# Routing steps of batch 0 placed between the attention units of batch 1, in one block

## The chip, the cores and the metric

One NeuronCore of a Trainium2 chip runs the whole program. It has a matmul engine (PE, or TensorE), a vector engine (DVE), an activation engine (ACT), a general-purpose engine (POOL), and a queue engine (SP) that issues most DMAs. Engines run their own instruction streams in order and meet by semaphores. The metric is the device time of one execution in microseconds (us), lower is better.

## The reference

The computation is a chain of four layers over x of shape (2, 1024, 256), which is 2 batches of 1024 tokens:

```
c  = cond(x)                       # gates, scans, projections, a layer norm
x1 = x + attn(c) @ Wproj + bproj   # per head: K = exp(-r * |k_i - q_j|^2), out = K v, 16 heads of 16
h  = cond2(x1, profile_ids)        # z = relu(x1 Wd + bd); y = x1 + z Wu + bu; layer norm, gain, bias
out = x1 + ffn(h)                  # router: softmax over 8 experts, top 2, capacity 512 rows per expert,
                                   # in token order; two matmuls with gelu; weighted scatter add; bias
```

The place of a token in its expert's 512 rows depends on the counts of all tokens before it, batch 0 first.

## The kernel before

The program is four blocks one after the other. A block ends with a barrier of all engines.

**Block A** computes `cond` and q, k and v for both batches. q and k are written to DRAM (`q_parts`, `k_parts`, 1 MB a piece) with their norms (`norm_parts`); v stays in SBUF as `vals`. Near its end SP writes a strip of ones into the operands of head group 0 (`place_ones`, four DMAs), loads that group's operands back (`load_operands`, 16 DMAs) and copies its values (`load_values`, `vg`). SP then waits for the last stores.

**Block B** is attention. Sixteen heads of two batches make NG = 8 groups of 4 heads; groups 0 to 3 are batch 0. A group is 32 units, so there are 256 units: unit n has two score matmuls on PE into one of three two-bank PSUM buffers `scores`, one exponential of 128 x 1024 on ACT into `probs`, and after every second unit PE multiplies four heads' `probs` with their values into `acc` (the function `values`). PE runs three units ahead of ACT with the scores. `acc` has two banks, one for each half of a group; DVE copies a finished half into `ost` (L701), and SP stores it to `oT` (`store_group`, L616) after the operand loads of the group after next. Each group also loads a value copy `vg`. Expert weights (`raw`) are loaded along the way, and POOL prepares `xr` (x + bias) and `xbu` (x + both biases).

**Block C** is routing, in CH = 4 chunks of 512 tokens, each through seven stages on two-bank buffers of `ps_c`: `proj` (attention output times Wproj; DVE adds `xr` and `xbu`), `t1` (transposes), `z` (down projection, relu), `y` (up projection; DVE: sum and layer norm, function `norm`), `t2` (transposes), `lg` (router logits; DVE: `choose`), `pre` (prefix counts; DVE: `slots`). Chunks are staggered by `LAG`. POOL then scales the rows (`rows`, L834 and L836) and scatters them to `slot_rows` with two indirect DMAs per tile of 128 tokens, eight a chunk (L848). ACT makes copies, relu, part of the norm and the expert 0 weights (L990, L991). The last thing is to load expert 0's rows, `load_rows`.

**Block D** is the experts, started by `turn(0)`, the transposes of expert 0's rows (L1259).

## Time and profile before

| what | value |
|---|---|
| median of 3 runs | 712.09 us (711.26 to 716.07) |
| the profiled execution's own time | 715.14 us |
| its span, first to last instruction | 713.4 us |
| mean granted PE clock | 0.929 |
| busy: PE, ACT, DVE, POOL | 613.9, 441.3, 276.1, 144.7 us |

The span is 1.7 us below that execution's own time. Busy time is a sum over blocks with different limits. The page's 40 slices of 17.8 us show it: PE is at 9 tenths or more from slice 9 to slice 21 with ACT at 9 too, then both fall (PE 8, 8, 6, 5, 5, 0) in slices 22 to 27 while DVE rises to 8, and the granted clock goes down to 5 tenths; from slice 29 on PE is full again.

### The profile page before, as it was taken

The page shows a single profiled execution, that of the slowest core. Times are in us where ns is not written, and L with a number is a line of the kernel's source. Part 1 is how long each engine was busy: PE and PEld are TensorE (multiplying, and loading weights), DVE is VectorE, ACT ScalarE, POOL GpSimd, SP SyncE. Part 2 cuts the span into 40 slices and gives each one's busy share as a digit, 9 for nine tenths or more (in the row PEclk, how much of TensorE's full clock was granted, in tenths as well). Part 3 has the DMA queues.
Part 4 walks back from the last instruction along what each step waited for, and adds up shares of the span by engine and source line. Part 5 has one row for each costly group of instructions (what it writes and reads, how often), then busy time and mean ns, then how long its engine had stood idle before and what let it go on. Part 6 is the DMA issues. An engine that isn't in the chain of part 4 may idle for free. (4 is left out here: it accounts for less than half of the span.)

```text
span 713.4 us, 8550 instructions
## 1 busy us (share of the span) xinstructions
PE 613.9 (86%) x3168; PEld 343.0 (48%) x3168; DVE 276.1 (39%) x609; ACT 441.3 (62%) x566; POOL 144.7 (20%) x126
## 2 busy tenths in 40 slices
PE   4999889929999999999999886550399999999992
PEld 1444565412222222222222475440288888888881
DVE  3299856510000000000000168884055656556531
ACT  2244344418999999999999532110176766777641
POOL 5300000000037000000000123677303213321333
PEclk9999999977999999999999997655599999999997
DMA  8250005787395583855800110101586444642222
GB/s 276 93 177 0 1 0 215 156 243 114 76 230 77 123 144 69 157 73 113 125 16 1 46 59 31 60 23 45 164 169 164 145 132 93 179 134 45 30 31 29
DMA packets 44155, 72.39 MB, mean 101 GB/s; under 512 B 6733, under 2 KB 32497, under 8 KB 44114
## 3 DMA queue, kind: packets, MB, share of 16 engines
q1 hardware_dynamic: 34434, 57.96, 33.7%
q0 software_dynamic: 9680, 13.89, 10.1%
q8 instruction: 25, 0.41, 0.3%
q14 instruction: 16, 0.13, 0.1%
HBM read 42.49 MB, written 26.35 MB: 96 GB/s over the span
## 5 line engine op out<-in xcount | busy, mean ns | idle before, releaser
L710 ACT ACTIVATE probs<-scores 128x1024 f32<-128x1024 f32 x256 | 235.0, 1566 | 16.9 <-PE scores L723 16.9
L731 PE MATMUL acc<-probs,vg 128*32 128x512 f32 x1024 | 137.7, 610 | 0.8 <-ACT probs L710 0.8
L701 DVE COPY ost<-acc 128x512 f32<-128x512 f32 x16 | 11.1, 692 | 240.4 <-PE acc L731 240.4
L1277 PE MATMUL ps_h<-xp,w1p 128*128 128x512 f32 x384 | 99.7, 400 | 2.4 <-DVE xp L1149 2.4
L1286 PE MATMUL ps_y<-w2p,hp 128*128 128x512 f32 x256 | 92.8, 397 | 0.8 <-DVE hp L1169 0.8
L1138 POOL DMA_INDIRECT out_rows<-ye,tok x32 | 52.2, 1631 | 145.0 <-DVE ye L1182 137.7
L1277 PEld LDWEIGHTS ps_h<-xp,w1p 128*128 128x128 f32 x384 | 69.5, 191 | 17.1 <-DVE xp L1149 2.8
L1169 DVE TENSOR_TENSOR hp<-stage,hp 128x512 fp32r<-128x512 f32 x64 | 44.3, 693 | 78.7 <-ACT hp L1218 78.5
L1288 PE MATMUL ps_y<-w2p,hp 128*128 128x256 f32 x256 | 72.1, 282 | 0.0
L723 PE MATMUL scores<-group_operands 52*128 52x512 f32 x256 | 59.1, 508 | 14.4 <-PEq L232 14.0
L1212 ACT ACTIVATE stage<-ps_h 128x512 f32<-128x512 f32 x64 | 38.2, 596 | 51.3 <-PE ps_h L1277 51.3
L723 PEld LDWEIGHTS scores<-group_operands 52*128 52x128 f32 x256 | 24.3, 190 | 81.6 <-ACT probs L710 67.0
L723 PE MATMUL scores<-ka,qa 52*128 52x512 f32 x256 | 58.5, 496 | 0.0
L723 PEld LDWEIGHTS scores<-ka,qa 52*128 52x128 f32 x256 | 23.8, 183 | 67.6 <-ACT probs L710 67.6
L1286 PEld LDWEIGHTS ps_y<-w2p,hp 128*128 128x128 f32 x256 | 48.2, 188 | 12.6 <-DVE hp L1169 1.1
L1288 PEld LDWEIGHTS ps_y<-w2p,hp 128*128 128x128 f32 x256 | 48.2, 188 | 2.3
L665 POOL TENSOR_TENSOR xr<-xr,rows_sb 128x1024 f32<-128x1024 f32 x4 | 9.4, 2379 | 172.2 <-DMA xr<-in_x 172.2
L1218 ACT ACTIVATE hp<-stage 128x512 fp32r<-128x512 f32 x64 | 40.5, 632 | 6.0 <-ACT stage L1212 0.7
L848 POOL DMA_INDIRECT slot_rows<-drow,sloti x32 | 34.4, 1074 | 21.8 <-DVE sloti L939 13.3
L731 PEld LDWEIGHTS acc<-probs,vg 128*32 128x32 f32 x1024 | 20.3, 109 | 33.9 <-issue 31.2
L816 POOL MEMSET before<- 128x128 f32 x1 | 0.2, 205 | 172.8 <-POOLq L658 172.8
L1259 PE MATMUL ps_t<-ident,xin 128*128 128x128 f32 x64 | 9.2, 292 | 25.3 <-DMA xin<-slot_rows 25.3
(171 smaller groups left out, 739.4 us busy)
## 6 DMA issues: line engine op xcount, KB each, us to landing
raw<-in_w SPq DMA_DIRECT2D x16, 1024.0 KB, 7.6
slot_rows<-xin POOLq DMA_DIRECT2D x8, 520.0 KB, 7.4
xin<-slot_rows SPq DMA_DIRECT2D x8, 520.0 KB, 4.0
q_parts<-xT_sb SPq DMA_DIRECT2D x4, 1024.0 KB, 4.3
k_parts<-somaT SPq DMA_DIRECT2D x4, 1024.0 KB, 9.4
group_operands<-q_parts SPq DMA_DIRECT2D x24, 128.0 KB
group_operands<-k_parts SPq DMA_DIRECT2D x24, 128.0 KB
qa<-q_parts SPq DMA_DIRECT2D x24, 128.0 KB
```

Of the source, the lines that this page charges most:

```text
L701: v.tensor_copy(ost[grp % 2][:, 512 * half:512 * half + 512], acc[:, half, :]).then_inc(evac, 1)
L710: nc.scalar.activation(probs[:, t2 % 3, 2 * pair:2 * pair + 2, :].rearrange("p a t -> p (a t)"), sc[n % 3][:, :], ACT.Exp).then_inc(exped, 1)
L723: last = nc.tensor.matmul(sc[n % 3][:, 512 * a:512 * a + 512], qa[i][64 * a:64 * a + KQ, pair, t * P:(t + 1) * P], ka[i][64 * a:64 * a + K ...
L731: last = nc.tensor.matmul(acc[32 * h:32 * h + 32, half, :], vg[grp % 2][:, t, HD * h:HD * h + 32], probs[:, t2 % 3, h, :], start=(t == 0), ...
L848: pool.indirect_dma_start(g.slots_dram, bass.IndirectOffsetOnAxis(ap=sloti[:, k, t:t + 1], axis=0), drow[:, t, :], None, bounds_check=NE * ...
L1138: pool.indirect_dma_start(g.out, bass.IndirectOffsetOnAxis(ap=tok[i][:, t:t + 1], axis=0), ye[i][:, t, :], None, bounds_check=NROWS - 1, o ...
L1169: v.tensor_tensor(hp[:, 1, f, :], stage[:, n % 4, :], hp[:, 0, f, :].bitcast(F32), ALU.subtract).then_inc(hlo, 1)
L1212: a(stage[:, n % 4, :], ps_h[:, n % 2, :], ACT.Gelu_apprx_tanh).then_inc(gel, 1)
L1218: a(hp[:, 0, f, :], stage[:, n % 4, :], ACT.Copy).then_inc(hhi, 1)
L1277: last = nc.tensor.matmul(ps_h[:, n % 2, :], w1p[e % 2][:, u, k, f * P:(f + 1) * P], xp[e % 2][:, w, k * CAP:(k + 1) * CAP], start=(m == 0 ...
L1286: nc.tensor.matmul(ps_y[:, t, :], hp[:, 0, f, t * P:(t + 1) * P], both, start=(f == 0), stop=(f == FT - 1), skip_group_check=True)
L1288: return nc.tensor.matmul(ps_y[:, t, 0:E], hp[:, 1, f, t * P:(t + 1) * P], w2p[i][:, f, 0, :], start=False, stop=(f == FT - 1), skip_group ...
```

## The change

Blocks B and C become one block, `block_bc`, and no barrier stands between them. The seven stages work on single PSUM banks: `proj`, `t1`, `y` and `t2` become two steps each. PSUM is one tensor of eight banks: six for the three score buffers, one (`ACC`) for the attention output in place of two, and one (`SIDE`) for routing steps. PE therefore waits before each of the 16 pieces (half groups) for the copy of the piece before it.

The table `AT` gives each routing step of chunks 0 and 1 (batch 0) a unit: chunk 0 from unit 144 to 188, chunk 1 from unit 192 to 236, always an even unit. PE issues the step behind the scores of unit n + 3. DVE does that step's work in the same order, and a piece's copy at units with n % 16 == 1. For these two chunks DVE does all of the evacuations and the norm; ACT does only one small exponential a chunk. The other two chunks (`late`) come after the attention on all eight banks. The bias sum moves from a POOL pass ahead of routing to `with_up_bias` per chunk, into one buffer `xu`. POOL does the two late `rows` before the two late dispatches.

The value copies `vg` are gone; PE reads `vals`. Operand buffers of both parities are now allocated for the whole program, the ones of both are placed early in block A, and block A's SP waits at its end for the last norm stores too. The operands' memory later holds expert 0's converted weights. Expert 0's raw weights load after groups 1 and 2; expert 1's share memory with `probs`, and load after the last unit.

```diff
-        early = right_side(until_c, "group0_operands", [P, 2, PAIRS, T], F32R)
...
-        g.vg0 = right_side(until_c, "vg0", [P, BT, VW])
...
+        operands = right_side(top, "operands", [P, 2, 2, PAIRS, T], F32R)
...
+        words = operands[:, :, :, :, :].rearrange("p i k c t -> p (i k c t)")
+        g.w1p0 = words[:, 0:2 * CT * FF].rearrange("p (u k f) -> p u k f", u=2, k=CT)
+        g.w2p0 = words[:, 2 * CT * FF:2 * CT * FF + 2 * FT * E].rearrange("p (f u n) -> p f u n", f=FT, u=2)
...
+        later = probs[:, :, :, :].rearrange("p b h t -> p (b h t)")
+        g.raw1 = [sbuf(top, "raw1_0", [P, CT, FF]), later[:, 0:CT * FF].rearrange("p (k f) -> p k f", k=CT)]
+        g.raw2 = [sbuf(top, "raw2_0", [P, FT, E]),
+                  later[:, CT * FF:CT * FF + FT * E].rearrange("p (k n) -> p k n", k=FT)]
...
+            sp.wait_ge(filled, 1)
+            for i in range(2):
+                place_ones(sp, g, i)
...
-                    place_ones(sp, g, 0, g.qa0, g.ka0)
...
-                    sp.wait_ge(val_ok, 2)
-                    load_values(sp, g, 0, g.vg0[:, :, :], g.loaded[0])
             for i in range(4):
                 sp.wait_ge(stored[i], 16 * B)
+            sp.wait_ge(nstored, 16 * 4 * B)
...
+    ps = s.enter_context(nc.psum_tensor("ps_bc", [P, 8, T // 2], F32))
+    sc = [ps[:, 2 * i:2 * i + 2, :].rearrange("p a t -> p (a t)") for i in range(3)]
+    ACC, SIDE = 6, 7
...
+    EARLY = CH // 2
+    AT = {("proj", 0): 0, ("proj", 1): 4, ("t1", 0): 8, ("t1", 1): 10, ("z", 0): 14, ("y", 0): 18, ("y", 1): 20,
+          ("t2", 0): 30, ("t2", 1): 32, ("lg", 0): 36, ("pre", 0): 44}
+    SOFT_AT = 41
+    first_unit = lambda c: 144 + 48 * c
+    side = {first_unit(c) + at: (st, c, j) for c in range(EARLY) for (st, j), at in AT.items()}
+    two = lambda st, c: [(st, c, 0), (st, c, 1)]
+    one = lambda st, c: [(st, c, 0)]
+    c2, c3 = EARLY, EARLY + 1
+    late = (two("proj", c2) + two("proj", c3) + two("t1", c2) + one("z", c2) + two("t1", c3) + two("y", c2) + one("z", c3)
+            + two("y", c3) + two("t2", c2) + one("lg", c2) + two("t2", c3) + one("pre", c2) + one("lg", c3) + one("pre", c3))
+    order = [side[n] for n in sorted(side)] + late
     step = {o: i for i, o in enumerate(order)}
-    buf = lambda o: ps[:, step[o] % 4]
+    bank_of = {o: (SIDE if o[1] < EARLY else (SIDE + late.index(o)) % 8) for o in order}
...
+            for grp in range(NG):
+                if grp + 2 < NG:
+                    sp.wait_ge(pv, 2 * BT * (grp + 1))
+                    load_operands(sp, g, grp + 2, loaded[grp % 2])
+                if grp in (1, 2):
+                    load_expert_half(sp, g, 0, grp - 1)
+                if grp in (5, 6):
+                    store_x1(sp, grp - 5)
+                store_group(sp, grp)
+            sp.wait_ge(pv, UNITS // PAIRS)
+            for second in range(2):
+                load_expert_half(sp, g, 1, second)
...
+            def with_up_bias(c):
+
+                pool.wait_ge(x1_ok, 2 * (c + 1))
+                if c:
+                    pool.wait_ge(y_ok, 2 * c)
+                p.tensor_tensor(xu[:, :, :], xr[:, tl(c), :], rowp[:, c * TC // BT, 0:1, :].to_broadcast([P, TC, E]),
+                                ALU.add).then_inc(xu_ok, 1)
...
+            for c in range(EARLY):
+                with_up_bias(c)
+                rows(c)
+                dispatch(c)
+            for c in range(EARLY, CH):
+                with_up_bias(c)
+            for c in range(EARLY, CH):
+                rows(c)
+            for c in range(EARLY, CH):
+                dispatch(c)
...
+            for n in range(UNITS):
+                if n % PIECE == 1 and n > PIECE:
+                    evacuate(n // PIECE - 1)
+                if n in side:
+                    st, c, j = side[n]
...
+            evacuate(2 * NG - 1)
+            for c in range(EARLY, CH):
+                for j in range(2):
+                    x1(c, j)
+            for c in range(EARLY, CH):
+                for j in range(2):
+                    summed(c, j)
+                norm(c)
+            for c in range(EARLY, CH):
+                choose(c)
+                slots(c)
...
+                for c in range(EARLY):
+                    if n == first_unit(c) + SOFT_AT:
+                        soft(c)
...
+                if t == 0 and t2:
+                    pe.wait_ge(evac, t2 // BT)
...
+                if n in side:
+                    routing(side[n])
+                if n % PAIRS == PAIRS - 1:
+                    values(n // PAIRS)
+            pe.wait_ge(evac, 2 * NG)
+            for o in late:
+                routing(o)
```

Where the instructions stand. First PE at unit 144, the first routing step of batch 0. In the rows of before, PE meets `proj` only behind the last values product (`ps_c` is routing's PSUM, `acc` the attention's):

```order
L723 MATMUL scores<-ka,qa 128x512 x2
L731 MATMUL acc<-probs,vg 32x512 x8
L658 UNCONDITIONAL_BRANCH
L1001 UNCONDITIONAL_BRANCH
L1028 MATMUL ps_c<-wproj_sb,oT 128x256 x8
L1011 MATMUL ps_c<-ident,xr 128x128 x8
L1028 MATMUL ps_c<-wproj_sb,oT 128x256 x8
L1037 MATMUL ps_c<-x1T,wd 128x512 x2
L1011 MATMUL ps_c<-ident,xr 128x128 x8
L1043 MATMUL ps_c<-wu,zT 128x256 x4
```

In the rows of the change, PE around units 144 to 152 (L1013 scores, L1023 values, L1051 `proj`, L1036 `t1`; all PSUM is `ps_bc`):

```order
L1013 MATMUL ps_bc<-operands 128x512 x2
L1051 MATMUL ps_bc<-wproj_sb,oT 128x256 x4
L1013 MATMUL ps_bc<-operands 128x512 x2
L1023 MATMUL ps_bc<-probs,vals 32x512 x4
L1013 MATMUL ps_bc<-operands 128x512 x4
L1023 MATMUL ps_bc<-probs,vals 32x512 x4
L1013 MATMUL ps_bc<-operands 128x512 x2
L1051 MATMUL ps_bc<-wproj_sb,oT 128x256 x4
L1013 MATMUL ps_bc<-operands 128x512 x2
L1023 MATMUL ps_bc<-probs,vals 32x512 x4
```

What moved: half a `proj` now stands between two score steps, and every values product behind it waits for it on PE.

Second, DVE over chunk 0. Before, its 16 copies of the attention output stand together and routing follows:

```order
L701 COPY ost<-acc 128x512 x16
L658 UNCONDITIONAL_BRANCH
L853 UNCONDITIONAL_BRANCH
L868 TENSOR_TENSOR xr<-ps_c,xr 128x1024
L869 TENSOR_TENSOR xbu<-ps_c,xbu 128x1024
```

Of the change (L811 is the copy, L817 the sum of `proj`, L825 and L834 the evacuations of `t1` and `z`, L843 the sum of `y`):

```order
L811 COPY ost<-ps_bc 128x512 x8
L817 TENSOR_TENSOR xr<-ps_bc,xr 128x512
L811 COPY ost<-ps_bc 128x512
L817 TENSOR_TENSOR xr<-ps_bc,xr 128x512
L825 COPY x1T<-ps_bc 128x512 x2
L834 TENSOR_SCALAR zT<-ps_bc,bd 128x512
L811 COPY ost<-ps_bc 128x512
L843 TENSOR_TENSOR y<-ps_bc,xu 128x512 x2
```

What moved: the ninth copy stands behind the sum of the first half `proj`, and the later ones between routing steps.

Third, PE behind the attention, the late chunks (L1061 `z`, L1067 `y`, L1036 `t1` and `t2`, L1078 `lg`):

```order
L1023 MATMUL ps_bc<-probs,vals 32x512 x8
L1051 MATMUL ps_bc<-wproj_sb,oT 128x256 x16
L1036 MATMUL ps_bc<-ident,xr 128x128 x8
L1061 MATMUL ps_bc<-x1T,wd 128x512 x2
L1036 MATMUL ps_bc<-ident,xr 128x128 x8
L1067 MATMUL ps_bc<-wu,zT 128x256 x4
L1061 MATMUL ps_bc<-x1T,wd 128x512 x2
L1067 MATMUL ps_bc<-wu,zT 128x256 x4
L1036 MATMUL ps_bc<-ident,y 128x128 x8
L1078 MATMUL ps_bc<-wr,xfT 128x8 x8
```

What moved: two chunks instead of four are left there, both `proj` first, and the first of them needs the attention output of the very last group.

## Rows read from the trace of the kernel before

**Rows 1.** Windows by stage: span, then busy us (instructions) of engines, PEclk, DMA, GB/s

```profile
0.00:160.30 160.30, 130.82 (x416) 68.53 (x416) 94.26 (x155) 57.52 (x55) 16.10 (x23) 0.96 0.42 129
160.30:398.60 238.30, 236.84 (x1536) 68.47 (x1536) 10.37 (x15) 234.98 (x256) 18.72 (x8) 0.98 0.55 99
398.60:508.80 110.20, 57.16 (x256) 46.44 (x257) 67.49 (x247) 20.98 (x30) 55.56 (x63) 0.71 0.15 49
```

**Rows 2.** Timeline early in attention: start us, us, engine, line, operation, tiles, count

```profile
170.06 0.73 PE L723 MATMUL scores<-group_operands 52*128 52x512 f32 x4
171.72 0.73 PE L723 MATMUL scores<-group_operands 52*128 52x512 f32 x4
...
175.11 0.91 PE L723 MATMUL scores<-group_operands 52*128 52x512 f32 x4
...
176.95 0.91 PE L723 MATMUL scores<-group_operands 52*128 52x512 f32 x4
```

**Rows 3.** Timeline, end of attention and the steps of routing on PE

```profile
397.45 1.06 PE L731 MATMUL acc<-probs,vg 128*32 128x512 f32 x8 [0.84 <-ACT probs L710]
398.64 0.69 DVE L701 COPY ost<-acc 128x512 f32<-128x512 f32 x1 [13.62 <-PE acc L731]
...
399.91 5.38 PE L1028 MATMUL ps_c<-wproj_sb,oT 128*128 128x256 f32 x16 [1.40 <-PEq L658]
...
406.61 1.09 PE L1011 MATMUL ps_c<-ident,xr 128*128 128x128 f32 x8 [1.32 <-DVE xr L868]
...
407.53 3.62 PE L1028 MATMUL ps_c<-wproj_sb,oT 128*128 128x256 f32 x16
...
410.99 1.88 PE L1037 MATMUL ps_c<-x1T,wd 128*128 128x512 f32 x4
...
424.45 1.92 PE L1043 MATMUL ps_c<-wu,zT 128*128 128x256 f32 x8
...
426.20 1.85 PE L1053 MATMUL ps_c<-wr,xfT 128*128 128x8 f32 x16
```

**Rows 4.** Issue and landing of oT stores: behind group 5, then behind group 7

```profile
340.25 1.24 SPq L599 DMA_DIRECT2D qa<-q_parts  x3
...
L616 SPq DMA_DIRECT2D oT<-ost x4: 591/594/1501, 347.4 to 350.2; - x4
...
DMA to landing us min/median/max: 7.4/7.8/8.1
...
DMA to landing us min/median/max: 2.3/2.3/2.4
```

**Rows 5.** Timeline, norm and choose of chunks 0 and 1

```profile
415.75 1.23 DVE L877 TENSOR_TENSOR y<-ps_c,xbu 128x1024 f32<-128x1024 f32 x1 [2.20 <-PE ps_c L1043]
...
422.67 1.07 PE L1011 MATMUL ps_c<-ident,y 128*128 128x128 f32 x8 [1.79 <-ACT y L972]
...
432.63 0.18 DVE L898 COPY lg<-ps_c 128x32 f32<-128x32 f32 x1
...
433.27 2.39 POOL L834 TENSOR_TENSOR drow<-y,rowp 128x1024 f32<-128x1024 f32 x1 [5.77 <-ACT y L972]
433.36 2.32 DVE L904 TENSOR_TENSOR dl<-mx 128x4 f32<-128x4 f32 x1
...
443.49 0.17 DVE L939 TENSOR_TENSOR sloti<-slotf,over 128x8 uint32<-128x8 f32 x1
```

**Rows 6.** Timeline, slots of chunk 2, and the first transposes of block D

```profile
479.79 0.17 DVE L939 TENSOR_TENSOR sloti<-slotf,over 128x8 uint32<-128x8 f32 x1
...
508.80 1.97 PE L1259 MATMUL ps_t<-ident,xin 128*128 128x128 f32 x8 [25.29 <-DMA xin<-slot_rows]
```

**Rows 7.** End of block A: SP's issues, and the landing of the last k stores

```profile
130.85 3.60 SPq L590 DMA_DIRECT2D group_operands<-ones_f  x4
...
L254 SPq DMA_DIRECT2D k_parts<-somaT x2: 512/631/750, 142.8 to 143.3; - x2
...
DMA to landing us min/median/max: 14.3/15.4/16.5
```

More of the change, by code:

```diff
@@ L1014, in _, with scores @@
[L1014 to L1019 removed]
+            def scores(n):
+                grp, half, t, pair = unit_of(n)
+                i = grp % 2
+                if n % (4 * BT) == 0:
+                    pe.wait_ge(loaded[i], LOADS * (grp // 2 + 1))
+                for a in range(2):
+                    last = nc.tensor.matmul(sc[n % 3][:, 512 * a:512 * a + 512],
+                                            qa[i][64 * a:64 * a + KQ, pair, t * P:(t + 1) * P],
+                                            ka[i][64 * a:64 * a + KQ, pair, 512 * half:512 * half + 512], start=True, stop=True)
+                last.then_inc(scored, 1)
@@ new lines, in values, with free @@
+            def values(t2):
+                grp, half, t, _ = unit_of(PAIRS * t2)
+                if t == 0 and t2:
+                    pe.wait_ge(evac, t2 // BT)
+                for h in range(HG):
+                    last = nc.tensor.matmul(ps[32 * h:32 * h + 32, ACC, :], vals[:, grp, t, HD * h:HD * h + 32],
+                                            probs[:, t2 % 3, h, :], start=(t == 0), stop=(t == BT - 1), skip_group_check=True)
+                last.then_inc(pv, 1)
+            def free(o):
+                read_of = {"proj": (x1_ok, 2), "t1": (t1_ok, 2), "z": (z_ok, 1), "y": (y_ok, 2), "t2": (t2_ok, 2),
+                           "lg": (lg_ok, 1), "pre": (off_ok, 1)}
+                for st, c, j in earlier[o]:
+                    read, per = read_of[st]
+                    pe.wait_ge(read, per * c + j + 1)
```

500 lines of the change are left out of this document (225 added, 275 removed).

## The prediction

> **What bounds the kernel now.** I read the page's slices first, then windows by stage, then the timeline at the two borders of block B. The reader is to see four stages, and that they have different limits [rows 1]. Block A ends at 160.3 us. Attention takes 238.3 us, and in it ACT is busy for 235.0: 256 exponentials at 0.918 us. PE is busy for 236.8 in the same stretch, but that busy time includes matmuls that stand behind a wait. Routing takes 110.2 us with PE busy for 57.2, DVE for 67.5 and POOL for 55.6: no engine is full, so this stage is a chain of small steps. The granted clock there is 0.71. Block D takes the rest of the 713.4 us span.
>
> How much room has PE in attention? Early in it, PE was late and caught up: two pairs of score steps start at 170.06 and 171.72, so PE's own pace is 1.66 us for two units. Later they start at 175.11 and 176.95, a pace of 1.84 (two units of 0.918 are 1.836), and that is ACT's [rows 2]. So PE has 0.178 us to spare in each pair of units, and no more.
>
> **What is moved into attention.** Batch 0's two chunks. PE's price of one chunk, start to next start or own duration [rows 3]: `proj` 3.46 (407.53 to 410.99), `t1` 0.92 (406.61 to 407.53), `z` 1.88, `y` 1.75 (424.45 to 426.20), `t2` 0.92 as `t1`, `lg` 1.85. `pre` (four small products) I take at 1.0, about one `t1`. Together 11.8, for two chunks 23.6 us. PE has no cover for it beyond its spare time: from unit 144 to unit 236 there are 46 pairs, 46 x 0.178 = 8.2. Two units of scores that ACT has in hand add 1.5, which PE repays in the last 20 units, where no step stands.
>
> **The added wait for the attention output's one bank.** Values of a new piece wait for DVE's copy. DVE began 0.13 us after the last product and took 0.69 [rows 3]. Without a routing step in the way PE fills all but 0.2 to 0.3 of this with two score steps (0.66 of the 1.66). Four of the 16 copies stand behind a routing evacuation on DVE: those of units 145 and 193 behind the sum of `proj`, those of 177 and 225 behind the second `t2`. There it is 0.13 + 0.69 + 0.69 + 0.1 after the step's end, less the one score step of 0.33: 1.27 us each, 5.1 for four, and two plain ones in the PE-bound stretch 0.5: 5.6. In groups 0 to 3 the spare 0.178 hides it almost fully. Queued behind that wait on PE are values and the next scores, and so ACT.
>
> The first `proj` waits for group 3's `oT`. Behind group 5 the stores were issued up to 350.2 and landed 7.8 later, 17.7 us after SP woke at 340.25 [rows 4]. The loads in front of them lose the 320 KB of `vg` (one sixth of the bytes): 1.6 less, 16.1. PE comes to unit 144's step 17 units after unit 127, less one values product: 14.7. Wait 1.4.
>
> Attention grows by 23.6 + 5.6 + 1.4 - 8.2 - 1.5 = **20.9 us**. Bounds: 13 (no waits at all), and 32 (23.6 + 5.6 + 3, no spare time recovered). DVE and POOL work of these chunks lies beside it: the norm has ten units (8 to 9 us) until `t2`, and DVE's part of it is about 5.1.
>
> **What is left behind attention.** Let E be the last values product's end, 398.51 [rows 3]. The late chunks' first `proj` needs the last group's stores: 0.82 for the copy, 0.1, three issues of 0.59 and a landing of 2.3 on a quiet queue [rows 4]: 5.0 us in which PE is idle. Before, batch 0's `proj` filled this time. Then, from the first `proj`:
>
> - Both `proj`: 3.46 each, but the first 16 matmuls took 5.38 after a pause of 1.4 us, part of them at the lower of the clock's two levels (1.2 GHz, half) [rows 3]. With 5 us of pause I take 9.8 for both.
> - `t1`, `z`, `y` of chunk 2 with two evacuations of 0.7 between: 0.9 + 0.7 + 1.9 + 0.8 + 1.8, to 15.9.
> - DVE: `y` to `t2` took 6.9 with a sum of 1.23, so the norm is 5.7, 5.1 without ACT's tail [rows 5]. Half a sum and a norm for chunk 2 (5.8), a sum and a norm for chunk 3 (6.4), to 28.1.
> - POOL's two `rows` of chunk 2 now fall on chunk 3's norm. A small DVE operation that meets one was held until it ended (L904: 2.32 us beside POOL's 2.39) [rows 5]. I add 2.2: to 30.3. Bounds 0 and 4.7 (both in full).
> - `choose` and `slots` of chunk 2: 432.63 to 443.66, less two sums of 1.2 that lay within [rows 5]: 8.6, with POOL in the way as it will be here: to 38.9.
> - From chunk 2's slots to `turn(0)`: 479.96 to 508.80, 28.8 us, with 16 scatters, their landing and one load [rows 6]. Before and after, POOL does the last 16 in a row. To 67.7.
>
> With the 5.0 this is 72.7, against 110.3 from E to 508.80: **37.6 less**. Bounds 33 (norm held in full) and 42 (not held, clock up at once).
>
> The Trainium skill, SBUF — State Buffer, section "Who interferes with whom", says that a DVE instruction with two SBUF inputs or in a two-port mode and a GpSimd instruction that reads SBUF exclude each other for a whole instruction, and that DVE instructions with at most one SBUF input outside these modes do not. By that rule chunk 3's bn_stats would run freely and the small sums and products behind them would be held, the 2.2 above; the sum by the full hold would be 2.5 longer. L904 agrees for its own kind; no row shows a bn_stats beside a POOL sum.
>
> **Block A.** SP spent 3.60 us issuing the ones of group 0 ahead of the operand loads; k's last stores were issued at 143.3 and landed up to 16.5 later, at 159.8, and held the barrier [rows 7]. Their queue was full with loads. Without the ones there and without `vg` (some 1 us) it drains earlier by 4.6 to 5; waiting for the norm stores, which are behind in the queue, costs 0.5 to 2. I take **4.0 less**; bounds 2 and 5. Expert 1's weights, loaded after attention, have 60 us until block D, and ACT's conversion of expert 0's is in the idle time behind the last exponential: nothing. Block D is unchanged.
>
> **Sum.** -4.0 + 20.9 - 37.6 = -20.7 us. The profiled execution's own time was 715.14 (span 713.4), 3.05 above the median 712.09; I put the same difference on the median: 691.4 us.
>
> **Rivals.**
>
> - *Mostly hidden.* PE's waits vanish in ACT's slack and the late chain is not held: -4 + 13 - 41.5, **680 us**. For it: ACT has three score buffers in hand. Against: 23.6 us of matmuls do not fit in 8.2 of spare time.
> - *Attention pays more.* PE waits at each of 22 steps for a semaphore or a bank, none of the spare time is won back, and the late norm is held in full: -4 + 32 - 33, **707 us**. For it: PE is in order, so any late input stops ACT after about two units. Against: steps are two or more units apart, longer than an evacuation.
> - *The tail does not shrink as said.* The late part is bound by the latency of one chunk, which stays, and by 16 scatters, which stay; it saves 10 only: **719 us**. For it: 28.8 us after the slots are fixed. Against: four norms and four choices one after another stand in the chain of before, and two are gone.
> - *The other side: DVE's chain comes into PE's path.* DVE is in order, and a copy of the attention output waits for the norm or `choose` ahead of it. DVE did 15.5 us of routing a chunk (67.5 less 5.3 of weights and copy, by 4) [rows 1]. If both chunks' work stands in front of copies, attention grows by 31 more: -4 + 52 - 37.6, **723 us**. It decides from 21 us on. Against: norm and `choose` have 13 units between them and the next copy.
>
> **How the numbers follow.** Chances: forecast 0.60 (684 to 699 by itself), mostly hidden 0.12, attention pays more 0.16, tail stays 0.05, DVE in the path 0.07. The range 680 to 707 leaves out the last two and the edges. A change under 1% is about what a measurement of this kernel cannot tell from none. Faster by over 1% (under 705): 0.60 + 0.12 and two thirds of the 0.16, 0.82. Within: 0.10. Slower: 0.08.
>
> **What would show it.** Attention's span should be near 259 us, with PE free of ACT waits from unit 144 to 236 and idle about 1.3 us ahead of four values products. The first late `proj` should start 5 us behind the last values product, at half clock. From there to `turn(0)` it should be 68 us, chunk 3's norm with a hold of about 2 us. Attention should start near 156. The forecast fails if ACT stays full in batch 1 (hidden), if PE waits for DVE at more than the named places, or if the tail is over 75 us.

## The result, and the profile after

Before 713.75 us, after 708.29 (medians of 8 runs each), ratio 0.9919 with a 95% interval of 0.9901 to 0.9937: 0.8% faster, where 691.4 was forecast and 707 was the end of the range. The forecast stood on a median of 3 runs, 712.09; on 713.75 the same 20.7 us less would be 693.1, so 1.7 us of the miss are the base and not the change. The profiled executions have spans of 713.4 and 707.4.

The same windows by stage as [rows 1], of the changed kernel. Columns: span, then busy us (instructions) of PE, PEld, DVE, ACT and POOL, granted clock, DMA share, GB/s. The stages are block A, batch 0's attention, the two stretches in which chunk 0 and chunk 1 run between the units, the last units, the late chunks, block D.

```profile
0.00:156.20 156.20, 130.44 (x416) 68.36 (x417) 94.28 (x155) 57.60 (x55) 16.27 (x25) 0.97 0.42 131
156.20:291.60 135.40, 134.83 (x870) 39.22 (x870) 5.53 (x8) 133.74 (x147) 11.41 (x26) 0.97 0.64 110
291.60:351.60 60.00, 56.57 (x356) 21.04 (x352) 18.06 (x71) 46.73 (x51) 7.14 (x3) 0.97 0.22 33
351.60:410.20 58.60, 56.36 (x356) 21.09 (x352) 18.07 (x71) 46.12 (x50) 15.10 (x11) 0.97 0.34 74
410.20:424.30 14.10, 12.96 (x94) 3.49 (x90) 0.69 (x1) 14.10 (x15) 7.82 (x8) 1.00 0.09 30
424.30:501.70 77.40, 32.15 (x129) 26.30 (x129) 29.46 (x127) 10.99 (x18) 32.73 (x23) 0.64 0.20 63
501.70:707.40 205.70, 190.10 (x960) 160.20 (x960) 103.95 (x192) 127.99 (x225) 54.36 (x33) 0.96 0.49 111
```

| Stage | before | after | measured | forecast |
|---|---|---|---|---|
| first scores start at | 160.4 | 156.2 | -4.2 | -4.0 |
| attention (to the last values product's end) | 238.1 | 268.0 | +29.9 | +20.9 |
| from there to the first transposes of block D | 110.3 | 77.5 | -32.8 | -37.6 |
| block D | 204.6 | 205.7 | +1.1 | 0 |

So the move is worth what it says in kind, but the attention pays 9 us more than forecast and the late part gives 4.8 less. In the two chunk stretches ACT is busy 46.7 of 60.0 and 46.1 of 58.6 us; PE is the bound, busy or waiting. Before, both were filled by ACT at 0.918 a unit: 44 us for 48 units.

Where PE's time goes there. The timeline of PE around units 172 to 184 (start us, us, engine, line, operation, tiles, count, idle time before in brackets; L1013 scores, L1023 values, L1036 the turn `t2`, L1078 `lg`):

```profile
324.53 0.73 PE L1013 MATMUL ps_bc<-operands 52*128 52x512 f32 x4
325.19 1.06 PE L1023 MATMUL ps_bc<-probs,vals 128*32 128x512 f32 x8
...
334.61 1.06 PE L1023 MATMUL ps_bc<-probs,vals 128*32 128x512 f32 x8 [1.07 <-DVE ost L811]
...
337.26 0.49 PE L1013 MATMUL ps_bc<-operands 52*128 52x512 f32 x2
337.69 1.95 PE L1078 MATMUL ps_bc<-wr,xfT 128*128 128x8 f32 x16
339.57 0.50 PE L1013 MATMUL ps_bc<-operands 52*128 52x512 f32 x2
340.00 1.32 PE L1023 MATMUL ps_bc<-probs,vals 128*32 128x512 f32 x8
341.26 1.22 PE L1013 MATMUL ps_bc<-operands 52*128 52x512 f32 x4
342.41 1.87 PE L1023 MATMUL ps_bc<-probs,vals 128*32 128x512 f32 x8
344.21 0.73 PE L1013 MATMUL ps_bc<-operands 52*128 52x512 f32 x4
```

Three things are to be seen. Two score steps in a row take 0.66 (324.53 to 325.19). Parted by a step they take 0.43 each (337.26 to 337.69, 339.57 to 340.00), 0.20 more. The values product behind the copy waits 1.07, near the forecast 1.27. And behind `lg` everything is slow: two values products with a pair of score steps between them take 4.2 us (340.00 to 344.21) where 2.65 is usual. Windows show the granted clock fall to half, the lower of the two levels (1.2 GHz), while PE has no idle time:

```profile
336.00:340.00 4.00, 4.00 (x32) 2.39 (x28) 0.29 (x3) 2.86 (x3) 0.00 (x0) 1.00 0.00 0
340.00:344.00 4.00, 4.00 (x22) 0.86 (x20) 2.44 (x23) 2.93 (x4) 0.00 (x0) 0.58 0.00 0
```

The same fall stands behind chunk 1's `lg` (0.59 in 398 to 402).

The late part, timeline of the engines' waits (L1051 `proj`, L995 ACT's tiles of the norm, L990 ACT's relu of `z`, L1067 `y`, L849 the first step of DVE's norm, L1000 ACT's reading of `t2`, L877 the first step of `choose`, L919 the last of `slots`, L1299 block D):

```profile
429.33 8.88 PE L1051 MATMUL ps_bc<-wproj_sb,oT 128*128 128x256 f32 x32 [5.11 <-DMA oT<-ost]
...
450.36 1.09 ACT L995 ACTIVATE y<-y,sd_c 128x256 f32<-128x256 f32 x2 [6.80 <-DVE sd_c L856]
451.36 0.67 ACT L990 ACTIVATE zT<-ps_bc,bd 128x512 f32<-128x512 f32 x1
...
452.17 3.75 PE L1067 MATMUL ps_bc<-wu,zT 128*128 128x256 f32 x8 [5.75 <-ACT zT L990]
...
456.68 1.40 DVE L849 BATCH_NORM_STATS2 stats_c<-y 128x6 f32<-128x256 f32 x4
...
461.11 1.09 ACT L995 ACTIVATE y<-y,sd_c 128x256 f32<-128x256 f32 x2 [9.09 <-DVE sd_c L856]
462.11 1.43 ACT L1000 ACTIVATE xfT<-ps_bc,colp 128x512 f32<-128x512 f32 x2
...
463.68 3.55 PE L1078 MATMUL ps_bc<-wr,xfT 128*128 128x8 f32 x16 [6.43 <-ACT xfT L1000]
...
467.27 0.19 DVE L877 COPY lg<-ps_bc 128x32 f32<-128x32 f32 x1 [5.54 <-PE ps_bc L1078]
...
472.65 0.17 DVE L919 TENSOR_TENSOR sloti<-slotf,over 128x8 uint32<-128x8 f32 x1
...
501.68 1.97 PE L1299 MATMUL ps_t<-ident,xin 128*128 128x128 f32 x8 [24.00 <-DMA xin<-slot_rows]
```

The first late `proj` starts 5.1 us behind the attention, as forecast. Then chunk 3's `z`, ready in PSUM at 446.4, is read by ACT only at 451.36, since ACT is in order and stands in its wait for chunk 2's norm. PE waits 5.75 for it, and behind that idle time the granted clock is 0.50 (452 to 456), so `y` takes 3.75 us. The same happens a second time: `t2` of chunk 2 was in PSUM at 457.3, but ACT reads it only at 462.11, behind its wait for chunk 3's norm. PE waits 6.43 for that, and `lg` takes 3.55 at half the clock. DVE waits 5.54 for `lg`, and `choose` starts 37.9 us behind the first `proj` where 30.3 was forecast.

### The profile page after: what moved, and what is told of

It reads as the page before. It is cut to its first block, busy times and chain, and to the rows that moved or that the text cites. A ratio compares the mean times of both kernels' runs of the same rounds, so it can differ in the third digit from the quotient of the medians.

```text
span 707.4 us, 8569 instructions
## 1 busy us (share of the span) xinstructions
PE 613.4 (87%) x3168; PEld 339.7 (48%) x3168; DVE 270.0 (38%) x625; ACT 437.3 (62%) x556; POOL 144.8 (20%) x126
## 4 chain that ended last, share of the span: by engine, by line
PE 63%; DVE 4%; issue 3%; ACT 3%; DMA 2%; POOL 2%; SPq 1%; POOLq 0%; DVEq 0%; ACTq 0%
PE ps_bc L1023 16%; PE ps_h L1317 13%; PE ps_bc L1013 12%; PE ps_y L1326 8%; PE ps_y L1328 4%; PE ps_bc L1051 2%; ACT probs L971 2%; PE ps_bc L1078 2%; PE ps_bc L1067 1%; DMA oT<-ost 1%; POOL slot_rows L779 1%; PE ps_t L1299 1%; PE ps_bc L1036 1%; DVE ost L811 1%; PE ps_bc L1061 1%
## 5 line engine op out<-in xcount | busy, mean ns | idle before, releaser
L971 ACT ACTIVATE probs<-ps_bc 128x1024 f32<-128x1024 f32 x256 | 239.4, 1303 | 39.1 <-PE ps_bc L1013 38.8
L1023 PE MATMUL ps_bc<-probs,vals 128*32 128x512 f32 x1024 | 139.5, 617 | 5.7 <-DVE ost L811 4.7
L1013 PE MATMUL ps_bc<-operands 52*128 52x512 f32 x512 | 114.0, 493 | 11.1 <-PEq L227 10.8
L1013 PEld LDWEIGHTS ps_bc<-operands 52*128 52x128 f32 x512 | 46.5, 188 | 141.8 <-ACT probs L971 117.7
L811 DVE COPY ost<-ps_bc 128x512 f32<-128x512 f32 x16 | 11.0, 689 | 141.2 <-PE ps_bc L1023 141.2
L1317 PE MATMUL ps_h<-xp,operands 128*128 128x512 f32 x192 | 51.8, 412 | 2.4 <-DVE xp L1189 2.4
L1317 PE MATMUL ps_h<-xp,w1p 128*128 128x512 f32 x192 | 49.0, 394 | 0.0
L1326 PE MATMUL ps_y<-w2p,hp 128*128 128x512 f32 x128 | 46.4, 397 | 0.8 <-DVE hp L1209 0.8
L1326 PE MATMUL ps_y<-operands,hp 128*128 128x512 f32 x128 | 46.3, 395 | 0.0
L1317 PEld LDWEIGHTS ps_h<-xp,operands 128*128 128x128 f32 x192 | 36.0, 198 | 10.7 <-DVE xp L1189 2.8
L1023 PEld LDWEIGHTS ps_bc<-probs,vals 128*32 128x32 f32 x1024 | 20.4, 109 | 43.2 <-issue 31.4
L1328 PE MATMUL ps_y<-w2p,hp 128*128 128x256 f32 x128 | 36.0, 281 | 0.0
L1299 PE MATMUL ps_t<-ident,xin 128*128 128x128 f32 x64 | 9.2, 292 | 24.0 <-DMA xin<-slot_rows 24.0
```

What stands on the lines that cost most here:

```text
L971: a(probs[:, t2 % 3, 2 * pair:2 * pair + 2, :].rearrange("p a t -> p (a t)"), sc[n % 3], ACT.Exp).then_inc(exped, 1)
L1013: last = nc.tensor.matmul(sc[n % 3][:, 512 * a:512 * a + 512], qa[i][64 * a:64 * a + KQ, pair, t * P:(t + 1) * P], ka[i][64 * a:64 * a + K ...
L1023: last = nc.tensor.matmul(ps[32 * h:32 * h + 32, ACC, :], vals[:, grp, t, HD * h:HD * h + 32], probs[:, t2 % 3, h, :], start=(t == 0), sto ...
L1317: last = nc.tensor.matmul(ps_h[:, n % 2, :], w1p[e % 2][:, u, k, f * P:(f + 1) * P], xp[e % 2][:, w, k * CAP:(k + 1) * CAP], start=(m == 0 ...
L1326: nc.tensor.matmul(ps_y[:, t, :], hp[:, 0, f, t * P:(t + 1) * P], both, start=(f == 0), stop=(f == FT - 1), skip_group_check=True)
L1328: return nc.tensor.matmul(ps_y[:, t, 0:E], hp[:, 1, f, t * P:(t + 1) * P], w2p[i][:, f, 0, :], start=False, stop=(f == FT - 1), skip_group ...
```

## The experiments

All compare with the kernel before on the same chip (its median was 713.8 to 714.2 with 11 to 17 runs); e1, e2, e3 and a1 ran on one chip, e4, e5, e6 and b1 on another, b2 on a third, the dummies on a fourth. "Attention" below is from the first scores to the end of the last values product in the profiled execution, "late" from there to the first transposes of block D; the changed kernel has 268.0 and 77.5.

| Run | us, median (runs) | ratio, 95% | attention | late |
|---|---|---|---|---|
| changed kernel | 708.29 (8) | 0.9901 to 0.9937 | 268.0 | 77.5 |
| e1_act_order | 705.85 (4) | 0.9845 to 0.9907 | 267.8 | 73.5 |
| e2_after_values | 704.22 (4) | 0.9839 to 0.9897 | 259.9 | 78.1 |
| e3_shift_two | 704.64 (4) | 0.9829 to 0.9896 | 262.7 | 78.7 |
| e4_lg_halves | 710.33 (10) | 0.9910 to 0.9970 | 269.2 | 78.1 |
| e5_copy_first | 699.83 (4) | 0.9787 to 0.9833 | 258.0 | 78.2 |
| e6_weights_early | 707.20 (6) | 0.9884 to 0.9947 | 268.0 | 74.6 |
| b1_all | 690.76 (5) | 0.9670 to 0.9722 | 258.0 | 70.2 |
| b2_lg_halves | 689.95 (6) | 0.9635 to 0.9687 | 255.9 | 71.3 |

The two last columns are those of one execution each. For the single edits of this table except e4 the median fell by less than they say: by 2.4, 4.1, 3.7, 8.5 and 1.1 us for e1, e2, e3, e5 and e6, where the part in question is 4.0, 8.1, 5.3, 10.0 and 2.9 us shorter. Runs of one kernel lie up to 9.0 us apart (e4). So the sizes below are those of the traces, and what each edit is worth in the median is known less well.

**ACT's order in the late part (e1).**

```diff
-            for o in late:
+            act_order = (two("t1", c2) + one("z", c2) + two("t1", c3) + one("z", c3) + c2y + two("t2", c2)
+                         + [("y", c3, 1)] + one("lg", c2) + two("t2", c3) + one("lg", c3))
+            for o in act_order:
```

Here `c2y` is `[("y", c2, 1)]`, the norm tiles of chunk 2. ACT's tiles get a semaphore of their own, since the one they shared with DVE's could otherwise be met out of order.

> Changed kernel with one edit: in the late part ACT takes both reads of t1, z of chunk 2 and chunk 3 ahead of its tiles of chunk 2's norm (and t2 of chunk 2 ahead of chunk 3's norm). Nothing is left out. Theory (ACT's own order holds the late chain: its relu of chunk 3's z waits behind the norm, its reading of t2 behind the next norm): PE's y of chunk 3 starts near 447 instead of 452.2, DVE takes chunk 3's sum right behind chunk 2's norm (451 instead of 454.3), choose of chunk 2 starts near 459 instead of 467.3 (up to 2 us later if POOL's sums hold chunk 3's norm), and the time falls by 4 to 7 us. Rival (the DVE and POOL chain or the dispatch ends at the same time anyway): less than 2 us, choose starts no earlier than 465.

Measured: late part 73.5, 4.0 less. The timeline of this kernel (L1072 `y`, L851 the first and L858 the last small step of the norm, L771 and L773 POOL's two `rows`, L879 the first of `choose`, L921 the last of `slots`):

```profile
448.33 1.97 PE L1072 MATMUL ps_bc<-wu,zT 128*128 128x256 f32 x8 [0.87 <-ACT zT L995]
...
452.64 2.36 POOL L771 TENSOR_TENSOR drow<-y,rowp 128x1024 f32<-128x1024 f32 x1 [3.67 <-ACT y L1000]
...
453.25 1.41 DVE L851 BATCH_NORM_STATS2 stats_c<-y 128x6 f32<-128x256 f32 x4
...
455.07 2.35 POOL L773 TENSOR_TENSOR drow<-drow,rowp 128x1024 f32<-128x1024 f32 x1
455.10 2.34 DVE L153 TENSOR_SCALAR variance_c<-mv_c 128x4 f32<-128x4 f32 x1
...
459.65 0.16 DVE L858 SCALAR_TENSOR_TENSOR sd_c<-mv_c,sd_c 128x4 f32<-128x4 f32 x1
...
460.38 0.18 DVE L879 COPY lg<-ps_bc 128x32 f32<-128x32 f32 x1
...
469.60 0.17 DVE L921 TENSOR_TENSOR sloti<-slotf,over 128x8 uint32<-128x8 f32 x1
```

`y` of chunk 3 starts at 448.33 instead of 452.17 though this attention ended 0.9 later, and `choose` starts at 460.38 instead of 467.27. Now the hold on chunk 3's norm that the prediction had priced at 2.2 is there: from its first step to L858 it takes 6.4 us beside POOL's two sums, where the changed kernel's norm, with POOL idle, took 4.2 (456.68 to 460.91). The prediction had no row of a `bn_stats` beside a POOL sum; here is one: L851 ran beside POOL's first sum in 1.41, as long as with POOL idle (1.40), and the whole hold falls on the small step L153, 2.34 beside the second. `choose` and `slots` beside chunk 3's sums take 9.4, where they took 5.6 alone. So, with the attention's end 0.9 later, 7.8 us are won ahead of `choose`, and 3.8 of them go back while POOL's sums stand beside it: 4.0. In the median 2.4 us of it are seen, below the 4 to 7 expected, and `choose` started at 460.4, where the rival had it no earlier than 465. From the first late `proj` to `choose` this kernel takes 30.1 us (430.26 to 460.38), where 30.3 was forecast, and its late part, 73.5, is near the forecast's 72.7: the forecast's list of steps was that of an ACT that is never in its own way.

**Steps behind the values product (e2).**

```diff
-    side = {first_unit(c) + at: (st, c, j) for c in range(EARLY) for (st, j), at in AT.items()}
+    side = {first_unit(c) + at + 1: (st, c, j) for c in range(EARLY) for (st, j), at in AT.items()}
...
-                if n in side:
-                    routing(side[n])
                 if n % PAIRS == PAIRS - 1:
                     values(n // PAIRS)
+                if n in side:
+                    routing(side[n])
```

> Changed kernel with one edit: every routing step of batch 0 stands one unit later and behind the values product, so no step parts two score steps, and the second t2 and the first proj stand behind the values that wait for DVE's copy. Nothing is left out. Theory (the attention pays about 0.2 us for each step that parts two score steps, 4.4 for 22, and about 3.5 for the copies queued behind a routing read on DVE): attention shrinks by 6 to 8 us, the idle time of values behind the copy is about 0.2 at every piece. Rival 1 (PE pays the matmuls alone and the waits are covered by the score buffers in hand): below 2 us. Rival 2 (a step behind values pays the same for the change of tile shape): only the 3.5 of the copies.

Measured: attention 8.1 shorter, the median 4.1. But not by the parts as expected: the waits behind the copy are 0.78, 0.84 and 0.49 in each chunk, 4.2 in all where the changed kernel has 4.7, since DVE's work for a step just ahead of the piece's end stands in front of the copy (at 313.15 a read of `z` of 0.75, and the copy at 313.82). What went are the parted scores (22 x 0.20 = 4.4), the wait for `oT` (1.2, since `proj` comes a unit later), and both falls of the clock (3.1; the granted clock is 1.00 behind both `lg`). That makes 9.2 with the 0.5 of the copies, against 8.1 measured. The size of the attention was right; of its two reasons the one on the copies was wrong, and the clock, which stood in neither theory, filled its place. That the falls went may be luck: e1, which leaves the steps where they were, had only one.

**The copies alone (e3).**

```diff
-    AT = {("proj", 0): 0, ("proj", 1): 4, ("t1", 0): 8, ("t1", 1): 10, ("z", 0): 14, ("y", 0): 18, ("y", 1): 20,
-          ("t2", 0): 30, ("t2", 1): 32, ("lg", 0): 36, ("pre", 0): 44}
+    AT = {("proj", 0): 2, ("proj", 1): 4, ("t1", 0): 8, ("t1", 1): 10, ("z", 0): 14, ("y", 0): 18, ("y", 1): 20,
+          ("t2", 0): 30, ("t2", 1): 34, ("lg", 0): 38, ("pre", 0): 44}
```

> Changed kernel with one edit: the first proj of each chunk stands two units later (2 instead of 0), the second t2 at 34 instead of 32 and lg at 38 instead of 36, so that no copy of the attention output stands behind a routing read on DVE. Nothing is left out. Theory (each of the four copies costs about 0.9 of its 1.27 us of idle time): 3 to 4 us less, and about 1.2 less again for the wait for oT. Rival (ACT's buffers and later spare time make it up): below 1 us.

Measured: attention 5.3 shorter. Every wait behind the copy is 0.22 (1.3 in all, 3.4 less), the wait for `oT` 0.33 (0.9 less), and the clock fell behind one `lg` only (1.5 less): 5.8 by the parts. The rival, below 1 us, falls (the median fell by 3.7): while PE is the bound, a wait of PE is paid nearly in full.

**What a parted pair costs (d1, d2).** Two dummies of the same size in batch 0, where no step runs, 48 times: two transposes between the score steps (d1, shown), or behind the values product at odd units (d2).

```diff
+                if 32 <= n < 128 and n % 2 == 0:
+                    for u in range(2):
+                        nc.tensor.transpose(ps[:, SIDE, u * P:(u + 1) * P], ident[:, :], ident[:, :])
```

> Changed kernel with work added in batch 0, where no routing runs: 48 times two 128x128 transposes into the routing bank, between the two score steps of a pair (units 32 to 126, every second). Outputs are the same. Two transposes alone are 0.25 us. Theory (a step that parts two score steps costs 0.2 more on top): a pair goes from 1.66 to 2.11 on PE, above ACT's 1.84, and groups 1 to 3 grow by about 13 us. Rival (only the matmuls count): 1.91 and about 3.4 us.

> Changed kernel with the same 48 pairs of transposes, but behind the values product of each pair of units. Theory (nothing is parted there): 1.91 a pair, groups 1 to 3 grow by about 3.4 us. Rival (any step between other steps pays about 0.2 for the change of tile shape): about 13 us, as between the scores.

Measured (one execution each): attention 288.0 and 280.2, that is 20.0 and 12.2 more than 268.0. From the first scores to PE's wait ahead of the first `proj`, the stretch with the dummies, it is 154.06 and 144.62 us, where the changed kernel has 135.95: 18.1 and 8.7 more. The timelines, between the scores and then behind the values:

```profile
244.80 1.07 PE L1023 MATMUL ps_bc<-probs,vals 128*32 128x512 f32 x8
245.79 0.51 PE L1013 MATMUL ps_bc<-operands 52*128 52x512 f32 x2
246.23 0.44 PE L1097 MATMUL ps_bc<-ident 128*128 128x128 f32 x2
246.60 0.50 PE L1013 MATMUL ps_bc<-operands 52*128 52x512 f32 x2
247.03 1.06 PE L1023 MATMUL ps_bc<-probs,vals 128*32 128x512 f32 x8
```

```profile
244.88 1.06 PE L1023 MATMUL ps_bc<-probs,vals 128*32 128x512 f32 x8
245.88 0.44 PE L1101 MATMUL ps_bc<-ident 128*128 128x128 f32 x2
246.25 0.73 PE L1013 MATMUL ps_bc<-operands 52*128 52x512 f32 x4
246.91 1.06 PE L1023 MATMUL ps_bc<-probs,vals 128*32 128x512 f32 x8
```

A pair takes 2.23 and 2.03 us; alone it is 1.66. So the two transposes behind the values cost 0.37, not the 0.25 reckoned from a row of them, and parting the scores costs 0.20 on top. Each theory had a part: this step pays 0.12 for standing between others, which neither had, and a step that parts the scores 0.20 more, as the first said. The growths follow: 48 x (2.23 - 1.84) is 18.7 and 48 x (2.03 - 1.84) is 9.1, against 18.1 and 8.7. The rest of the 20.0 and 12.2 lies behind the dummies: the first `proj` waited longer (2.95 and 2.25) and ran at half the clock (3.65 and 3.75), and in each run the clock fell behind one `lg` instead of two. The Trainium skill, TensorE: Matmul & The Clock Gate, section "Part 3: Packing small matmuls", says that matmuls on different row groups of the array run beside each other. That fits four score products in 0.66 and two in 0.43. The 0.20 itself is read from the rows above; that it is such an overlap which is lost was not shown.

**What the small products do to the clock (d3).**

```diff
+                if n in (38, 70, 102):
+                    for u in range(16):
+                        nc.tensor.matmul(ps[:, SIDE, NE * u:NE * u + NE], ident[:, :], ident[:, 0:NE], start=True,
+                                         stop=True)
```

> Changed kernel with work added in batch 0: at units 38, 70 and 102 sixteen 128x8 products into the routing bank, the form of lg, with no wait ahead of them. Theory (these small products themselves lower the granted clock behind them): within 5 us behind each the granted clock falls to 0.5 for 2 to 3 us, the matmuls there take twice as long, and each place costs 1.9 + 1.6 = 3.5 less 1 to 2 won back. Rival (the fall at 341 us needs the idle time ahead of lg): the clock stays at 1.00 and each place costs 1.9 less what is won back.

The expectation was written for `lg`'s size, but `lg` is eight products and this is sixteen. Measured (one execution): attention 283.9. From the first scores to PE's wait ahead of the first `proj` it is 14.7 us longer than in the changed kernel, 4.9 for each place. Windows around the first place; the products start at 194.80 with no idle time ahead and take 4.96:

```profile
194.00:196.00 2.00, 2.00 (x18) 1.39 (x13) 0.00 (x0) 2.00 (x3) 0.00 (x0) 1.00 1.12 141
196.00:198.00 2.00, 2.00 (x16) 2.00 (x15) 0.00 (x0) 0.55 (x1) 0.00 (x0) 0.76 1.04 117
198.00:200.00 2.00, 2.00 (x11) 1.95 (x10) 0.00 (x0) 0.00 (x0) 0.06 (x1) 0.50 1.05 164
```

PE is busy throughout and the granted clock still falls to half, here while the small products run. At the other two places they ended at full clock, in 3.7 us, and it fell behind them (0.65 in 234 to 236, 0.68 in 268 to 270). Idle time ahead isn't needed; the rival falls. In b1 and e5 too the clock fell behind `lg` with no idle time ahead.

**`lg` in halves (e4),** two units apart, at 36 and 38.

```diff
+                if side.get(n + 2, ("", 0))[0] == "lg":
+                    routing(side[n + 2], range(2))
                 if n in side:
-                    routing(side[n])
+                    routing(side[n], range(2, TC) if side[n][0] == "lg" else range(TC))
```

> Changed kernel with one edit: lg of batch 0 runs as two steps of four 128x8 products each, two units apart (36 and 38), instead of one step of eight at 36; the copy wait of 1.07 us ahead of it stays. Nothing is left out. Theory (eight small products in one go lower the granted clock behind them; in the changed kernel it fell to 0.50 behind lg in both chunks, 1.6 us each): the clock stays at 1.00 there, attention shrinks by 3.2 less about 0.3 for each added step, 2.6 us. Rival (the idle time ahead of it lowers the clock, not the products): the fall stays and the time is the same or 0.6 more.

Measured: both falls are gone, though the 1.07 us wait ahead of `lg` stayed. From the first values product behind chunk 0's `proj` to the last wait behind a copy, the kernel with halves takes 112.0 us (301.19 to 413.23), the changed kernel 114.5 (296.70 to 411.22): 2.5 less, as expected. But the attention as a whole took 1.2 more, and the median, 710.3, is not told from the changed kernel's. The loss of 3.7 us lies ahead of that stretch. In every run the attention starts at half the clock; here it came back some 2 us later than in the changed kernel (0.50 in 164 to 166, where that has 1.00), and ACT waited 1.07 for scores. The other 2.7 are at unit 144:

```profile
296.29 3.52 PE L1051 MATMUL ps_bc<-wproj_sb,oT 128*128 128x256 f32 x8 [2.30 <-DMA oT<-ost]
```

Here `proj` waited 2.30 for group 3's `oT` instead of 1.19, and the clock was at half behind that idle time (0.51 in 296 to 298), so it took 3.52 instead of 1.97. That step isn't touched by the edit, and such waits come without it too: e1 waited 2.44 at the same place, d1 2.95, d2 2.25 and d3 2.43. In d1, d2 and d3 `proj` then took 3.65, 3.75 and 3.40; in e1 it took 1.97. So what the profile shows of e4 is the gain expected and a loss at other places. The ten runs of e4 lie from 704.1 to 713.1, wider than the changed kernel's (706.8 to 709.2); how often its `proj` is late was not measured, so whether the halves alone are worth anything in the median stays open.

**Copy first, and steps at the piece's end (e5).**

```diff
+    AT = {("proj", 0): 3, ("proj", 1): 5, ("t1", 0): 9, ("t1", 1): 11, ("z", 0): 15, ("y", 0): 19, ("y", 1): 21,
+          ("t2", 0): 31, ("t2", 1): 33, ("lg", 0): 37, ("pre", 0): 47}
...
-                if n % PIECE == 1 and n > PIECE:
-                    evacuate(n // PIECE - 1)
+                if n % PIECE == PIECE - 1 and n < UNITS - 1:
+                    evacuate(n // PIECE)
```

with the steps behind the values product as above.

> Changed kernel with the steps of batch 0 behind the values product, as in the run with steps after values, and besides DVE takes the copy of the attention output right behind the last unit of a piece, ahead of a routing read of the same unit; steps z, the first t2 and pre stand at these units (15, 31, 47), so that PE runs them while the copy is made. Nothing is left out. Theory (what is left of the copy waits, 4.2 us there, goes, and no step parts two score steps): attention 3 to 5 us shorter than with steps after values, that is 257 to 255 and 11 to 13 below the changed kernel's 268.0. Rival (the clock falls more often without these pauses, or ACT's pace bounds it first): no shorter than 259.

Measured: attention 258.0, between theory (255 to 257) and rival (259). No values product in the whole attention waits for a copy, 4.2 less than with the steps merely behind values. Only 1.9 of that arrives: behind chunk 1's `lg` the clock fell (values 1.90, scores 1.22), 1.5 us, which the earlier run had not, and at the attention's start the clock came back late as in e4, with the same wait of ACT (1.08). Both were right in part.

**Weights' low parts early (e6).** DVE's two subtractions stand ahead of the late `x1` instead of at the end.

```diff
             evacuate(2 * NG - 1)
+            dve.wait_ge(g.whi, 1)
+            v.tensor_tensor(g.w1p0[:, 1, :, :], g.raw1[0][:, :, :], g.w1p0[:, 0, :, :].bitcast(F32), ALU.subtract)
+            v.tensor_tensor(g.w2p0[:, :, 1, :], g.raw2[0][:, :, :], g.w2p0[:, :, 0, :].bitcast(F32),
+                            ALU.subtract).then_inc(g.wlo, 1)
```

> Changed kernel with one edit: DVE's two subtractions for the low parts of expert 0's weights (2.29 us each) stand ahead of the first late x1, where DVE is idle for 8 us, instead of behind the slots of chunk 3. Nothing is left out. Theory (two scatters of POOL took 2.95 and 1.90 us instead of 0.97 beside these subtractions, with two SBUF inputs): all sixteen scatters take 0.97, the first transposes of block D start 2.9 us earlier and the time falls by 2 to 3 us. Rival (the two scatters are slow because POOL waits for chunk 3's slots and its queue, not for the port): no change.

In the changed kernel the scatters beside the subtractions (L954, L955); the other scatters there take 0.97 to 1.00:

```profile
479.91 2.29 DVE L954 TENSOR_TENSOR operands<-raw,operands 128x2048 fp32r<-128x2048 f32 x1
480.09 2.95 POOL L779 DMA_INDIRECT slot_rows<-drow,sloti  x1 [0.30 <-DVE sloti L919]
482.11 2.28 DVE L955 TENSOR_TENSOR operands<-raw,operands 128x2048 fp32r<-128x2048 f32 x1
483.35 1.90 POOL L779 DMA_INDIRECT slot_rows<-drow,sloti  x1 [0.30 <-issue]
```

With the edit, the scatter that starts as chunk 3's slots come, and the subtraction in its new place:

```profile
427.08 2.29 DVE L944 TENSOR_TENSOR operands<-raw,operands 128x2048 fp32r<-128x2048 f32 x1 [1.58 <-ACT operands L978]
...
480.56 0.97 POOL L779 DMA_INDIRECT slot_rows<-drow,sloti  x1 [0.31 <-DVE sloti L919]
```

Measured: the late part is 74.6, 2.9 less, as (2.95 - 0.97) + (1.90 - 0.97) gives. The kernel before has the same two slow scatters (2.95 and 1.90), so they are no cost of the move. The median fell by 1.1 with runs from 704.4 to 710.2, so the time alone would not show it; the trace does. The Trainium skill, SBUF — State Buffer, section "Who interferes with whom", says that a DVE instruction with two SBUF inputs and a GpSimd instruction that reads SBUF exclude each other. The trace agrees: the scatter, which reads its slots, was held.

**Block A alone (a1)**, in the kernel before: the ones of group 0 placed at the head of block A's stores.

```diff
+            sp.wait_ge(filled, 1)
+            place_ones(sp, g, 0, g.qa0, g.ka0)
...
-                    sp.wait_ge(filled, 1)
-                    place_ones(sp, g, 0, g.qa0, g.ka0)
```

> Kernel before with one edit: the ones of group 0 are placed at the head of block A's stores instead of between k's stores and the loads. Nothing is left out. Theory (SP's 3.6 us of issues ahead of the operand loads hold the barrier): block A ends 3 to 4 us earlier, time 3 to 4 less. Rival (what shortened block A by 4.2 was the value copies that are gone and the bytes they moved): below 1 us.

Measured: 711.01 (10 runs) against 714.14, ratio 0.9954 (0.9936 to 0.9973), 3.1 us. The first scores start at 158.00 instead of 160.45, 2.4 us earlier, a little less than the 3 to 4 expected and well over the rival's 1. So the ones are over half of the changed kernel's 4.2. The rest was not tried by itself: the bytes of `vg` may be it, or chance, as the runs with the changed kernel's block A start their scores between 155.3 and 157.7.

**Together (b1), and with `lg` in halves (b2).** The edits e1, e5 and e6, then `lg` in halves besides.

> Changed kernel with three of the edits together: ACT's order of the late part, steps behind values with the copy first, weights' low parts early. Nothing is left out. If the terms add, 708.3 less 3 to 4, 11 to 13 and 2 to 3: about 690 (688 to 693). If the late chain holds what ACT's order gave back, or the weights' subtractions meet the late x1, 693 to 697.

> The combined kernel (ACT's order, steps behind values with the copy first, weights' low parts early) with lg of batch 0 as two steps of four products each, at 35 and 37, instead of one of eight at 37. Nothing is left out. In the combined kernel the clock fell behind lg in both chunks with no idle time ahead of it. Theory (the run of small products lowers the clock): no window of attention's second half below 1.00, attention 2 to 3 us shorter (two falls of 1.6 less two added boundaries of 0.1 to 0.3), 688 us. Rival (the fall has another cause, or ACT's pace takes what is won): attention within 1 us of 258.0, 690 to 692.

Measured: 690.76 and 689.95. In the first the terms add nearly as expected: attention 10.0 less, as in e5, late part 7.3 less (e1 and e6: 4.0 + 2.9), and 690.76 lies in the 688 to 693 expected. The medians of the single edits add up to 12.0 less only, the three edits together took off 17.5; why is open. In b1 the clock fell behind both `lg`, with no idle time ahead of either; with the halves it fell behind none, and the attention is 2.1 shorter. That is the 2 to 3 us expected, but the 688 us expected did not come: in the medians, on two chips, only 0.8 is seen, less than the runs spread. Attention and late part of the last kernel (b2), windows as above:

```profile
157.60:413.50 255.90, 254.40 (x1664) 83.78 (x1664) 42.34 (x151) 238.44 (x259) 41.54 (x48) 0.99 0.46 84
413.50:484.80 71.30, 30.81 (x132) 24.92 (x129) 35.32 (x127) 11.26 (x18) 29.82 (x23) 0.67 0.22 69
```

Against the kernel before the ratio is 0.9661 (0.9635 to 0.9687): the same move, with its steps placed otherwise, is worth 3.4% instead of 0.8%.

## Why the prediction was wrong, point by point

Two steps failed. The attention's sum put the effect of the moved steps on the attention's own matmuls at nothing, and it was 7.5 us. The late part's list from `y` to `choose` followed DVE alone, and came to 30.3 us where 37.9 were measured.

- **Block A, -4.0:** right, -4.2.
- **Matmuls of the moved steps, 23.6:** mis-sized. Start to next start the changed kernel has 1.90 for half a `proj`, 0.58 for each half turn, 1.91 for `z`, 1.06 for half a `y`, 1.88 for `lg`, 0.56 for `pre`: 12.6 a chunk, 25.2 in all. The prices of whole steps behind one another were taken for halves that stand alone: a half costs 0.12 to 0.19 more than half of the whole, while `z` and `lg`, which were not divided, cost 0.03 more. Only `pre` was less than the 1.0 set.
- **What the steps do to the attention's own matmuls:** left out. Parted score steps cost 22 x 0.20 = 4.4 (shown by the dummies), and the two falls of the clock behind `lg` 3.1 (with `lg` in halves, e4 and b2, there were none). These 7.5 us are most of the 9.0 that the forecast lacked; the mis-sized steps are another 1.6. This step failed.
- **Copy waits, 5.6:** right in kind and place. Measured 4.7: 0.95 and 1.07 at the four named places instead of 1.27, 0.22 at the plain ones.
- **Wait for `oT`, 1.4:** right, 1.19 in the profiled run; 1.14 to 2.44 in others with `proj` at the same unit.
- **Spare time and buffers, -9.7:** nearly right. The terms measured are 25.2 + 4.4 + 3.1 + 4.7 + 1.2 = 38.6, the attention grew by 29.9, so 8.7 came back. (The lower bound is 23.6 - 8.2 - 1.5 = 13.9, where the prediction has 13.)
- **Start of the late part, 5.0, and both `proj`, 9.8:** right, 5.1 and 8.7.
- **`y` to `choose`, "to 30.3":** wrong, 37.9. This step failed. The list took DVE's chain as the only one and left out that ACT and PE are in order too: ACT's read of chunk 3's `z` stood behind the norm of chunk 2 (4.9 us after it was ready), its read of chunk 2's `t2` behind the norm of chunk 3 (4.9), and PE's `t2` of chunk 2 behind `y` of chunk 3. Behind both waits PE ran at half the clock. With ACT's order changed this piece took 30.1, and the late part 73.5, against 72.7 forecast.
- **POOL's hold on chunk 3's norm, 2.2:** in the changed kernel it didn't occur, as the norm came when POOL was done; in e1 it did, with 2.2. `choose` and `slots` then took 5.6 instead of 8.6, which gave back 3.0 of the 7.6 lost ahead of them.
- **Slots to block D, 28.8:** right, 28.9.
- **Block D, 0:** 1.1 longer; in the other runs it took 204.5 to 206.1, so this is not told from none.

The sum: -4.2 + 29.9 - 32.8 + 1.1 = -6.0, the difference of the spans. Of the rivals "attention pays more" is the nearest (707), but by luck, as its reasons did not come true: its spare time was not lost, and its norm was not held. Of the signs of failure that the forecast named, only the tail came near: it is 77.5 us from the attention's end, where the limit was 75, but 72.4 from the first late `proj`, where 68 was forecast.

## What to carry to other kernels

A step that is put between the matmuls of a full engine costs its own time, something for standing alone between others, and what it does to its neighbours and to the granted clock; measure it as a dummy in place before adding up prices read where steps follow one another. Where engines run in order, write out each engine's own queue, not only the chain of the busiest one: two reads of ACT behind its waits for a norm cost 4 us (e1 moved both; what each costs was not tried). Put a step where its engine would wait anyway (behind the last product of a piece, with the copy issued first), and move a two-input DVE operation out of POOL's way.
